# Counting one-hots made group by group from a scalar of each partition, in a graph-layer kernel

## The chip, the cores and the metric
One core of a Trainium2 chip. The time is that of one execution on the device, in microseconds; the number to be predicted is the median over several executions. Engines go by the profile's names: PE (TensorE), DVE (VectorE), ACT (ScalarE), POOL (GpSimd) and SP (SyncE, which only issues transfers here).

## What is computed
6250 nodes with 128 features each, 106250 edges sorted by their target `dst`:

```python
h = relu(layernorm(x))
agg_src  = segment_sum(h[src], dst, num_segments=6250)
agg_edge = segment_sum(edge_attr, dst, num_segments=6250)
out = x + relu(concat([h, agg_src, agg_edge], axis=1) @ W.T + b)
```

## The kernel before
Edges are taken in 69 batches of 1536 and a tail. For `agg_edge`, every batch (an "edge item") has its 12 x 128 edges multiplied with one-hots of their node within a narrow window; ScalarE copies that partial sum (L687), TensorE places it with another one-hot (L1192), and VectorE adds it into `agg` at the batch's first node (L941). For `agg_src` the last 25 batches and the tail are done in the same way with rows of h gathered by GpSimd (L550, 12 gathers to a batch, a ring of three batches). That makes 96 items.

The first 44 batches of `agg_src` are not gathered but counted. The nodes are taken in 804 groups of 5. For each group a product of two one-hots gives a matrix that says how often which source node occurs: the 128 edges of a group lie on the partitions, `key` says which of 49 tiles and 5 nodes an edge belongs to (245 values), `lane` which of the tile's 128 lanes. For each group TensorE multiplies the lanes' one-hot (128 x 128, stationary) with the keys' one-hot (128 x 245, moving). Two groups are a pair and share a PSUM bank (two products, L1248); there are 402 pairs. ScalarE copies the pair's counts as fp16 into `counts` (L695). After 24 pairs (a superblock) TensorE multiplies the counts with h in two fp16 halves, 98 products (`sum_counts`, L1203), strewn over the pairs of the next superblock, and VectorE adds the result (L947).

VectorE makes the one-hots four groups at a time, two pairs, 201 times: `group_keys` (L954) compares 4 x 245 elements and `group_lanes` (L960) 4 x 128. Both are comparisons of two tensors. So that two fp16 elements lie side by side, the groups are interleaved in twos (the innermost dimension of `hot` is the group), and the constant rows `iota_key` and `iota_lane` hold every number twice. `hot` has two buffers: the keys of four groups wait until TensorE has counted the four groups before the last.

The order of work is written out by hand in "ticks", one for each pair and some more. In tick t TensorE does the counting products of pair t, its share of `sum_counts`, the placing product of the item of tick t - 1, and the sums of the item of tick t. VectorE does in tick t: the keys of the next four groups (t even), the one-hots for the item of tick t + 2 (L890 or L902, and L915), the lanes of the four groups, some checks in early ticks, then the addition of the item of tick t - 2 (L941) and of sums (L947), and the end of a final quad (L972, L976). All engines work in program order. `final_products` (L1222 to L1224) of up to four node tiles waits until all additions into them are done.

The addition of an item needs the batch's first node as a register: `base_of` (L928) loads up to four values at a time from `base_i`, and each is held against a lower and an upper bound.

Of the kernel before, what the change touches and what calls it, by code (L numbers as in the profile page):

```python
# [7 lines left out]
F16 = mybir.dt.float16  # L8
# [4 lines left out]
P = 128  # L13
# [7 lines left out]
def build(nc, x, src, dst, edge_attr, w, b, out):  # L21
    nodes, feats = x.shape
# [28 lines left out]
    KEYW = TILES * GN  # L51
    HB = 4
# [57 lines left out]
    for n, (_, i) in enumerate(sorted(low + high)):  # L110
        t = FIRST_ITEM + n * (PAIRS - FIRST_ITEM - 3) // (FULL + 1)
        while t in ITEM_AT:
            t += 1
        ITEM_AT[t] = ("e", i)
# [45 lines left out]
    for n, q in sorted((needed(q), q) for q in range(NQ)):  # L160
        t = ADD_TICK[n] + 1
# [17 lines left out]
    with ctx:  # L179
        def sb(name, shape, dt=F32):  # L180
            return ctx.enter_context(nc.sbuf_tensor(name, shape, dt))
# [4 lines left out]
        def sem(name):  # L186
            return ctx.enter_context(nc.semaphore(name))
# [7 lines left out]
        counts = [counts_all[:, s, :].rearrange("p (a n) -> p a n", a=TILES) for s in range(2)]  # L195
        edge_rows = sb("edge_rows", [P, 2, J, KK, P])
        gathered = sb("gathered", [P, GR, JK, 2, P], F16)
        hot = sb("hot", [P, 2, 2, KEYW + P, 2], F16)
        iota_key = sb("iota_key", [P, KEYW, 2], F16)
        iota_lane = sb("iota_lane", [P, P, 2], F16)  # L200
        key = sb("key", [P, GPAD], F16)
        lane = sb("lane", [P, GPAD], F16)
        rel = sb("rel", [P, JK, FULL])
# [15 lines left out]
        iota = sb("iota", [P, 512])  # L219
# [22 lines left out]
        start = sb("start", [P, GCH])  # L242
# [64 lines left out]
        cnt = banks[4:6]  # L307
# [62 lines left out]
        s_hot = sem("group_onehots_ready")  # L370
# [344 lines left out]
        def _(dve):  # L715
            steps = [0]

            def then(ins):
                steps[0] += 1
                ins.then_inc(s_dve, 1)  # L720
                dve.wait_ge(s_dve, steps[0])
# [9 lines left out]
            nc.vector.tensor_copy(first_node[:, :], first_node_i[:, :])  # L731
            nc.vector.tensor_copy(mod32, mod32_i)
            nc.vector.tensor_copy(bound[:, :], bound_i[:, :])
            then(nc.vector.tensor_copy(iota_lane[:, :, :], iota[:, 0:P].unsqueeze(2).broadcast_to([P, P, 2])))

            def find_tiles():

# [32 lines left out]
            def statistics(c):  # L770
                dve.wait_ge(s_x[c], 16 if c < CHUNKS - 1 else 32)
                for t in range(CT):
                    last = nc.vector.bn_stats(stats[:, t, :], hx[:, c * CT + t, :])
                then(last)
                for t in range(CT):
                    last = nc.vector.bn_aggr(mv[:, c * CT + t, :], stats[:, t, :])
                last.then_inc(s_var, 1)
                dve.wait_ge(s_var, c + 1)
# [141 lines left out]
            def base_of(kind, i):  # L920

                if i == FULL:
                    return nc.values_load(tail_lo[0:1, 0:1], engines=DVE_ENGINE, min_val=0, max_val=nodes - 1)
                region = (kind, i >= COUNT_BATCHES)
                if i not in bases.setdefault(region, {}):
                    bases[region].clear()
                    n = min(4, (FULL if i >= COUNT_BATCHES else COUNT_BATCHES) - i)
                    _, got = nc.values_load_multi_w_load_instructions(base_i[0:1, i:i + n], engines=DVE_ENGINE, min_val=0,  # L928
                                                                      max_val=nodes - 1)
                    for k in range(n):  # L930
                        bases[region][i + k] = got[k]
                return bases[region][i]
# [16 lines left out]
            def group_keys(m):  # L949
                if m * HB == P:  # L950
                    dve.wait_ge(s_keyc, 6)
                if m >= 2:
                    dve.wait_ge(s_cnt, 2 * (m - 1))
                nc.vector.tensor_tensor(  # L954
                    hot[:, m % 2, :, 0:KEYW, :],
                    key[:, m * HB:(m + 1) * HB].rearrange("p (q g) -> p q g", g=2).unsqueeze(2).broadcast_to([P, 2, KEYW, 2]),
                    iota_key[:, :, :].unsqueeze(1).broadcast_to([P, 2, KEYW, 2]), ALU.is_equal)

            def group_lanes(m):
                nc.vector.tensor_tensor(  # L960
                    hot[:, m % 2, :, KEYW:KEYW + P, :],
                    lane[:, m * HB:(m + 1) * HB].rearrange("p (q g) -> p q g", g=2).unsqueeze(2).broadcast_to([P, 2, P, 2]),
                    iota_lane[:, :, :].unsqueeze(1).broadcast_to([P, 2, P, 2]), ALU.is_equal).then_inc(s_hot, 1)

            def finish(n):

# [13 lines left out]
            index_tiles()  # L980
            scales(0)
            statistics(1)
            nc.vector.tensor_copy(iota_key[:, :, :], iota[:, 0:KEYW].unsqueeze(2).broadcast_to([P, KEYW, 2]))
            for c in range(1, CHUNKS):
                if c + 1 < CHUNKS:
                    statistics(c + 1)
# [14 lines left out]
            for t in range(TICKS):  # L1001
                counted = t < PAIRS and t % 2 == 0 and t // 2 + 1 < HOTS
                if counted:
                    group_keys(t // 2 + 1)
# [83 lines left out]
        def _(pe):  # L1088
            pe.wait_ge(s_const, 3)
            pe.wait_ge(s_later, 1)  # L1090
            for g in range(GCH):
                for c in range(FTC):
                    rows_ = P if c < FTC - 1 else FTL
                    last = nc.tensor.matmul(made[:, g:g + 1], later[0:rows_, c, g * P:(g + 1) * P], ones16[0:rows_, :],
                                            start=(c == 0), stop=(c == FTC - 1))
# [16 lines left out]
            def turn_rel():  # L1112
                pe.wait_ge(s_rel, 1)
                pe.wait_ge(s_idx, 1)
                pe.wait_ge(s_keyc, 2)
                by_jk = rows[0:FULL, :].rearrange("n (j p k) -> n j k p", j=J, k=KK)
                for jk in range(JK):
                    nc.tensor.transpose(turned_rel(jk), by_jk[:, jk // KK, jk % KK, :], ident[0:FULL, 0:FULL])
                nc.tensor.transpose(turned[1][:, 5 * FULL:6 * FULL], spread[0:FULL, :], ident[0:FULL, 0:FULL])
                nc.tensor.matmul(turned[1][0:1, 6 * FULL:7 * FULL], lo[0:FULL, 0:1], ident[0:FULL, 0:FULL], start=True,  # L1120
                                 stop=True).then_inc(s_relT, 1)

            def turn_h(k):
                c, (t0, t1) = k // 2, HALVES[k % 2]
                pe.wait_ge(s_y, c + 1)
                if k >= 3:
                    pe.wait_ge(s_hTc, k - 2)
                for t in range(t0, t1):
                    last = nc.tensor.transpose(hbank[k % 3][:, (t - t0) * P:(t - t0 + 1) * P], hx[:, c * CT + t, :], ident[:, :])  # L1129
                last.then_inc(s_hT, 1)  # L1130
# [3 lines left out]
            for jk in range(JK):  # L1134
                last = nc.tensor.transpose(sums[0][:, jk * GATHERS:(jk + 1) * GATHERS], by_jk[:, jk // KK, jk % KK, :],  # L1135
                                           ident[0:GATHERS, 0:GATHERS])
# [3 lines left out]
            for c in range(3):  # L1140
                last = nc.tensor.transpose(half[1][:, c * P:(c + 1) * P], w_sb[:, c, :], ident[:, :])
# [99 lines left out]
            for t in range(TICKS):  # L1241
                if t < PAIRS:
                    m, q = divmod(t, 2)
                    pe.wait_ge(s_hot, m + 1)
                    if t >= 2:
                        pe.wait_ge(s_cntc, t - 1)
                    for g in range(2):
                        last = nc.tensor.matmul(cnt[t % 2][:, g * KEYW:(g + 1) * KEYW], hot[:, m % 2, q, KEYW:KEYW + P, g],  # L1248
                                                hot[:, m % 2, q, 0:KEYW, g], start=True, stop=True)
                    last.then_inc(s_cnt, 1)  # L1250
                if t in TURN_AT:
                    turn_h(TURN_AT[t])
                if t == 12:
                    turn_rel()
                if t == 41:
                    turn_keys(1)
                if t == 44:
                    pe.wait_ge(s_keyc, 3)
                    turn_lanes(1, made, 0)
                if t == 48:  # L1260
                    pe.wait_ge(s_keyc, 4)
                    turn_keys(2)
                if t == 51:
                    pe.wait_ge(s_keyc, 5)
                    turn_lanes(2, made, 0)
                if t == 71:
                    pe.wait_ge(s_wrong, 1)
                    nc.tensor.matmul(made[0:1, 0:3], ones[:, :], wrong[:, :], start=True, stop=True).then_inc(s_wrongT, 1)
                if t in SUM_AT:
                    sum_counts(*SUM_AT[t])  # L1270
                if t == AHEAD:
                    last_products_ahead()
                if t - 1 in ITEM_AT:
                    place_item(NUMBER[ITEM_AT[t - 1]])
                if t in ITEM_AT:
                    kind, i = ITEM_AT[t]
                    if kind == "e":
                        sum_edges(i)
                    else:
                        sum_gathered(i)  # L1280
                if t in FINAL_AT:
                    final_products(f)
                    f += 1
# [45 lines left out]
```

## Time and profile before

| | us |
|---|---|
| median of 3 runs | 492.54 (492.04 to 493.48) |
| the profiled execution | 493.72 |
| its span | 491.9 |
| PE busy | 426.4 (87%) |
| DVE busy | 350.6 (71%) |
| POOL busy | 347.5 (71%) |
| ACT busy | 302.1 (61%) |

The span is that of the instructions of one execution taken with the profiler; the execution's own time is a little longer. Busy times are the time in which an engine had at least one instruction under way. Up to about 50 us the kernel loads, normalizes and finds the groups' edges; from about 53 to 470 us it counts, gathers and sums; the rest is the last superblock and the last outputs. The granted clock of PE is 0.98 of full speed over the span.

### The profile page before, as it was taken

The page shows a single profiled execution, that of the slowest core. Times are in us where ns is not written, and L with a number is a line of the kernel's source. Part 1 is how long each engine was busy: PE and PEld are TensorE (multiplying, and loading weights), DVE is VectorE, ACT ScalarE, POOL GpSimd, SP SyncE. Part 2 cuts the span into 40 slices and gives each one's busy share as a digit, 9 for nine tenths or more (in the row PEclk, how much of TensorE's full clock was granted, in tenths as well). Part 3 has the DMA queues.
Part 4 walks back from the last instruction along what each step waited for, and adds up shares of the span by engine and source line. Part 5 has one row for each costly group of instructions (what it writes and reads, how often), then busy time and mean ns, then how long its engine had stood idle before and what let it go on. Part 6 is the DMA issues. An engine that isn't in the chain of part 4 may idle for free.

```text
span 491.9 us, 14023 instructions
## 1 busy us (share of the span) xinstructions
PE 426.4 (87%) x5370; PEld 351.6 (71%) x5370; DVE 350.6 (71%) x941; ACT 302.1 (61%) x597; POOL 347.5 (71%) x340
## 2 busy tenths in 40 slices
PE   1005777799899999999999999999999999998995
PEld 1005535578688878887887788878887888887894
DVE  6994767797876877677777767777778678766611
ACT  8859874366875676466655755666567456664510
POOL 2647688777777877777777777777777777777700
PEclk9999958799999999999999999999999999999999
DMA  9876314456667676776776768767777686765211
GB/s 233 207 218 174 83 43 134 143 167 200 181 210 225 197 209 213 216 221 192 234 202 202 196 207 246 215 183 229 214 203 233 174 259 200 226 193 152 57 49 29
DMA packets 74555, 90.61 MB, mean 184 GB/s; under 512 B 7719, under 2 KB 69224, under 8 KB 74487
## 3 DMA queue, kind: packets, MB, share of 16 engines
q1 hardware_dynamic: 63767, 68.47, 46.2%
q0 software_dynamic: 10720, 21.20, 16.3%
q8 instruction: 46, 0.75, 0.6%
q14 instruction: 22, 0.18, 0.1%
HBM read 83.24 MB, written 6.40 MB: 182 GB/s over the span
## 4 chain that ended last, share of the span: by engine, by line
PE 68%; POOL 9%; DVE 8%; issue 5%; ACT 5%; DMA 3%; DVEq 1%; SPq 0%; ACTq 0%
PE bank L1203 27%; PE bank L1248 16%; PE bank L1164 10%; POOL gathered L550 8%; PE bank L1192 4%; PE bank L1222 2%; PE bank L1224 2%; PE bank L1179 2%; PE bank L1223 2%; ACT hx L625 2%; DVE hot L954 2%; ACT counts L695 2%; DMA counts<-in_dst,at_tile_i 1%; POOL counts L550 1%; PE bank L1129 1%
## 5 line engine op out<-in xcount | busy, mean ns | idle before, releaser
L550 POOL DMA_INDIRECT gathered<-h_dram,idx x300 | 314.7, 1049 | 92.4 <-issue 92.1
L695 ACT CAST counts<-bank 128x490 f16<-128x490 f32 x402 | 228.1, 575 | 97.6 <-PE bank L1248 87.5
L1203 PE MATMUL bank<-counts,h 128*128 128x240 f16 (+1 forms) x1666 | 223.9, 265 | 0.0
L1203 PEld LDWEIGHTS bank<-counts,h 128*128 128x128 f16 x1666 | 160.0, 97 | 14.8
L1248 PE MATMUL bank<-hot 128*128 128x245 f16 x804 | 157.7, 279 | 14.8 <-DVE hot L960 7.3
L954 DVE TENSOR_TENSOR hot<-key,iota_key 128x980 f16<-128x980 f16 x201 | 133.5, 664 | 34.1 <-PE bank L1248 31.9
L1248 PEld LDWEIGHTS bank<-hot 128*128 128x128 f16 x804 | 69.1, 101 | 48.2 <-issue 24.4
L960 DVE TENSOR_TENSOR hot<-lane,iota_lane 128x512 f16<-128x512 f16 x201 | 84.4, 420 | 0.0
L941 DVE TENSOR_TENSOR agg<-agg,bank 128x104 f32 x96 | 25.0, 261 | 64.1 <-PE bank L1192 52.8
L687 ACT COPY part<-bank 128x128 f32<-128x128 f32 x96 | 25.4, 265 | 66.8 <-PE bank L1164 46.0
L1164 PE MATMUL bank<-edge_rows,onehot 128*32 128x128 f32 x1662 | 61.6, 281 | 0.0
L1164 PEld LDWEIGHTS bank<-edge_rows,onehot 128*32 128x32 f32 x1662 | 42.4, 111 | 13.6 <-issue 12.6
L1192 PE MATMUL bank<-place,part 128*128 128x104 f32 x188 | 36.8, 278 | 3.5 <-issue 2.7
L890 DVE TENSOR_TENSOR onehot<-rel,iota 128x384 f32<-128x384 f32 x69 | 38.3, 555 | 0.0
L1192 PEld LDWEIGHTS bank<-place,part 128*128 128x128 f32 x188 | 28.6, 192 | 8.2 <-issue 4.3
L915 DVE TENSOR_TENSOR place<-iota,shift_in 128x104 f32<-128x104 f32 x94 | 24.4, 260 | 0.0
L625 ACT ACTIVATE hx<-hx,shift,rstd 128x128 f32<-128x128 f32 x49 | 19.5, 479 | 7.6 <-DVE shift L784 7.6
L972 DVE TENSOR_TENSOR bank<-bank,b_all 128x512 f32<-128x512 f32 (+2 forms) x13 | 8.4, 648 | 22.1 <-PE bank L1224 22.1
L1135 PE MATMUL bank<-ident,counts 25*128 25x25 f32 x12 | 1.6, 286 | 24.6 <-POOL counts L569 24.6
L1224 PE MATMUL bank<-wT,agg 128*128 128x128 f32 x98 | 18.9, 276 | 0.6 <-DVE counts L976 0.6
L1135 PEld LDWEIGHTS bank<-ident,counts 25*128 25x128 f32 x12 | 1.4, 205 | 24.7 <-POOL counts L569 24.7
L1222 PE MATMUL bank<-wT,hx 128*128 128x128 f32 x94 | 18.8, 282 | 0.0
(140 smaller groups left out, 279.3 us busy)
## 6 DMA issues: line engine op xcount, KB each, us to landing
edge_rows<-in_edge_attr SPq DMA_DIRECT2D x69, 768.0 KB
gathered<-h_dram,idx POOLq DMA_INDIRECT x300
x_ring<-in_x SPq DMA_DIRECT2D x11, 256.0 KB
result<-x_ring SPq DMA_DIRECT2D x11, 256.0 KB, 2.5
hx<-in_x SPq DMA_DIRECT2D x6, 448.0 KB, 6.8
h_dram<-h SPq DMA_DIRECT2D x6, 448.0 KB
agg<-in_dst SPq DMA_DIRECT2D x1, 414.0 KB
gathered<-in_dst SPq DMA_DIRECT2D x1, 384.0 KB
```

The costliest lines, as they stand in the source:

```text
L550: pool.indirect_dma_start(out=dest, out_offset=None, in_=table, in_offset=bass.IndirectOffsetOnAxis(ap=index, axis=0)).then_inc(done, 16)
L625: last = nc.scalar.activation(hx[:, t, :], hx[:, t, :], ACT.Identity, bias=shift[:, t:t + 1], scale=rstd[:, t:t + 1])
L695: nc.scalar.copy(counts[s % 2][:, :, 2 * GN * n:2 * GN * (n + 1)], cnt[t % 2][:, 0:2 * KEYW].rearrange("p (n a) -> p a n", a=TILES)).then_ ...
L890: nc.vector.tensor_tensor(onehot[:, e % 2, :, :], rel[:, :, i:i + 1].broadcast_to([P, JK, W1]), iota[:, 0:W1].unsqueeze(1).broadcast_to([P ...
L954: nc.vector.tensor_tensor(hot[:, m % 2, :, 0:KEYW, :], key[:, m * HB:(m + 1) * HB].rearrange("p (q g) -> p q g", g=2).unsqueeze(2).broadca ...
L960: nc.vector.tensor_tensor(hot[:, m % 2, :, KEYW:KEYW + P, :], lane[:, m * HB:(m + 1) * HB].rearrange("p (q g) -> p q g", g=2).unsqueeze(2) ...
L1164: last = nc.tensor.matmul(sum1[n % 2][W1 * j:W1 * (j + 1), 0:P], onehot[0:rows_, e % 2, j * KK + k, :], edge_rows[0:rows_, e % 2, j, k, :] ...
L1192: nc.tensor.matmul(placed_sum[:, 0:W2], part[0:rows_, n % 2, :], to, start=True, stop=True).then_inc(s_i2, 1)
L1203: last = nc.tensor.matmul(sums[s % 2][:, 0:SB_SIZE[s] * GN], h16[:, n // 2, n % 2, :], counts[s % 2][:, n // 2, 0:SB_SIZE[s] * GN], start= ...
L1222: nc.tensor.matmul(o, hx[:, t, :], wT[:, 0, :], start=True, stop=False)
L1224: last = nc.tensor.matmul(o, agg[:, 1, t * P:(t + 1) * P], wT[:, 1, :], start=False, stop=(n != NQ - 1 or t == q1 - 1))
L1248: last = nc.tensor.matmul(cnt[t % 2][:, g * KEYW:(g + 1) * KEYW], hot[:, m % 2, q, KEYW:KEYW + P, g], hot[:, m % 2, q, 0:KEYW, g], start=T ...
```

## The change
The one-hots of the four groups are made by eight instructions, each of which compares a constant row (one number per element, not two) with one scalar in each partition: a column of `key` or `lane`. `hot` is laid out group by group, and so the counting products read rows without a step. The loads of first nodes no longer hold the values against bounds.

```diff
-        hot = sb("hot", [P, 2, 2, KEYW + P, 2], F16)
-        iota_key = sb("iota_key", [P, KEYW, 2], F16)
-        iota_lane = sb("iota_lane", [P, P, 2], F16)
+        hot = sb("hot", [P, 2, HB, KEYW + P], F16)
+        iota_key = sb("iota_key", [P, KEYW], F16)
+        iota_lane = sb("iota_lane", [P, P], F16)
...
                     _, got = nc.values_load_multi_w_load_instructions(base_i[0:1, i:i + n], engines=DVE_ENGINE, min_val=0,
-                                                                      max_val=nodes - 1)
+                                                                      max_val=nodes - 1, skip_runtime_bounds_check_because="dst holds nodes, from 0 to nodes - 1")
...
-                nc.vector.tensor_tensor(
-                    hot[:, m % 2, :, 0:KEYW, :],
-                    key[:, m * HB:(m + 1) * HB].rearrange("p (q g) -> p q g", g=2).unsqueeze(2).broadcast_to([P, 2, KEYW, 2]),
-                    iota_key[:, :, :].unsqueeze(1).broadcast_to([P, 2, KEYW, 2]), ALU.is_equal)
+                for g in range(HB):
+                    nc.vector.tensor_scalar(hot[:, m % 2, g, 0:KEYW], iota_key[:, :], key[:, m * HB + g:m * HB + g + 1], None, ALU.is_equal)
...
-                nc.vector.tensor_tensor(
-                    hot[:, m % 2, :, KEYW:KEYW + P, :],
-                    lane[:, m * HB:(m + 1) * HB].rearrange("p (q g) -> p q g", g=2).unsqueeze(2).broadcast_to([P, 2, P, 2]),
-                    iota_lane[:, :, :].unsqueeze(1).broadcast_to([P, 2, P, 2]), ALU.is_equal).then_inc(s_hot, 1)
+                for g in range(HB):
+                    last = nc.vector.tensor_scalar(hot[:, m % 2, g, KEYW:KEYW + P], iota_lane[:, :], lane[:, m * HB + g:m * HB + g + 1], None,
+                                                   ALU.is_equal)
+                last.then_inc(s_hot, 1)
...
-                        last = nc.tensor.matmul(cnt[t % 2][:, g * KEYW:(g + 1) * KEYW], hot[:, m % 2, q, KEYW:KEYW + P, g],
-                                                hot[:, m % 2, q, 0:KEYW, g], start=True, stop=True)
+                        last = nc.tensor.matmul(cnt[t % 2][:, g * KEYW:(g + 1) * KEYW], hot[:, m % 2, 2 * q + g, KEYW:KEYW + P],
+                                                hot[:, m % 2, 2 * q + g, 0:KEYW], start=True, stop=True)
```

The two copies that make `iota_lane` and `iota_key` (L734, L983) are half as long accordingly.

## Rows read from the trace of the kernel before
**Rows 1.** The page: busy time by engine, and the chain that ended last.
```profile
PE 426.4 (87%) x5370; PEld 351.6 (71%) x5370; DVE 350.6 (71%) x941; ACT 302.1 (61%) x597; POOL 347.5 (71%) x340
...
PE 68%; POOL 9%; DVE 8%; issue 5%; ACT 5%; DMA 3%; DVEq 1%; SPq 0%; ACTq 0%
```
**Rows 2.** Busy time by stretch; the columns are named in the first line.
```profile
core 0: us, PE busy (x) PEld busy (x) DVE busy (x) ACT busy (x) POOL busy (x), PEclk, DMA share, GB/s
60.00:100.00 40.00, 29.67 (x261) 19.35 (x261) 29.52 (x79) 20.04 (x41) 31.73 (x28) 0.74 0.37 106
...
180.00:220.00 40.00, 39.34 (x505) 33.06 (x506) 28.55 (x71) 22.72 (x45) 30.55 (x32) 1.00 0.72 214
...
sum 400.00, PE 382.04 PEld 312.93 DVE 298.37 ACT 246.87 POOL 310.04; mean PE 38.20 PEld 31.29 DVE 29.84 ACT 24.69 POOL 31.00
```
**Rows 3.** Waits from 60 to 460 us: total, times, longest.
```profile
DVE agg L941 <- PE bank L1192: 40.2, 40, 1.7
DVE hot L954 <- PE bank L1248: 28.9, 52, 2.1
...
DVE bank L972 <- PE bank L1224: 17.0, 10, 2.3
...
DVE agg L941 <- issue: 10.5, 11, 1.7
```
**Rows 4.** GpSimd's gathers: the page's group, the line's durations, one in the timeline.
```profile
L550 POOL DMA_INDIRECT gathered<-h_dram,idx x300 | 314.7, 1049 | 92.4 <-issue 92.1
...
L550 POOL DMA_INDIRECT gathered<-h_dram,idx x300: 940/945/2683, 53.3 to 458.2; - x150
...
61.28 2.68 POOL L550 DMA_INDIRECT gathered<-h_dram,idx  x1 [0.30 <-issue]
```
**Rows 5.** Timeline of VectorE, 60 to 64 us: start, duration.
```profile
60.33 0.66 DVE L954 TENSOR_TENSOR hot<-key,iota_key 128x980 f16<-128x980 f16 x1
60.91 0.41 DVE L960 TENSOR_TENSOR hot<-lane,iota_lane 128x512 f16<-128x512 f16 x1
61.24 0.66 DVE L954 TENSOR_TENSOR hot<-key,iota_key 128x980 f16<-128x980 f16 x1
```
**Rows 6.** Busy time and count of L954 by stretch.
```profile
60.00:100.00 40.00, 11.59 (x18) 0.74 0.37 106
100.00:420.00 320.00, 103.94 (x157) 1.00 0.70 208
420.00:460.00 40.00, 12.61 (x19) 1.00 0.64 187
```
**Rows 7.** Durations of line 871, whose scalar is a constant.
```profile
L871 DVE TENSOR_SCALAR x_ring<-key x1: 364/364/364, 122.7 to 122.7; 128x804 f16<-128x804 f16 x1
```
**Rows 8.** Groups of VectorE: busy us, mean ns of one, idle before.
```profile
L741 DVE TENSOR_SCALAR h<-gathered,firsts 128x896 f16<-128x896 f32 x7 | 4.3, 679 | 0.0
L776 DVE BATCH_NORM_AGGREGATE mv<-stats 128x2 f32<-128x6 f32 x49 | 4.0, 153 | 0.2
...
L796 DVE TENSOR_SCALAR counts<-counts,first_node 128x128 f32<-128x128 int32 x7 | 1.5, 279 | 0.5 <-DMA counts<-in_dst,at_tile_i 0.5
```
**Rows 9.** Timeline of VectorE in the prologue: start, time from first start to last end.
```profile
7.87 1.87 DVE L741 TENSOR_SCALAR h<-gathered,firsts 128x896 f16<-128x896 f32 x3
...
26.98 1.26 DVE L796 TENSOR_SCALAR counts<-counts,first_node 128x128 f32<-128x128 int32 x6
```
**Rows 10.** Loads of first nodes: durations at L928, then VectorE's timeline behind one.
```profile
L928 DVEq FUSED_REGOPS  x94: 183/183/206, 78.0 to 466.0; - x94
L928 DVEq SEQ_ASSERT  x94: 23/23/36, 78.2 to 466.2; - x94
...
261.61 0.27 DVE L941 TENSOR_TENSOR agg<-agg,bank 128x104 f32 x1 [0.97 <-issue]
```
**Rows 11.** Timeline of TensorE, 250.4 to 251.4 us.
```profile
250.28 0.38 PE L1248 MATMUL bank<-hot 128*128 128x245 f16 x2
250.50 0.67 PE L1203 MATMUL bank<-counts,h 128*128 128x240 f16 x5
251.01 0.38 PE L1248 MATMUL bank<-hot 128*128 128x245 f16 x2
```

More of the change, by code:

```diff
@@ L733, in _ @@
             nc.vector.tensor_copy(bound[:, :], bound_i[:, :])
-            then(nc.vector.tensor_copy(iota_lane[:, :, :], iota[:, 0:P].unsqueeze(2).broadcast_to([P, P, 2])))
+            then(nc.vector.tensor_copy(iota_lane[:, :], iota[:, 0:P]))
             def find_tiles():
@@ L982, in _ @@
             statistics(1)
-            nc.vector.tensor_copy(iota_key[:, :, :], iota[:, 0:KEYW].unsqueeze(2).broadcast_to([P, KEYW, 2]))
+            nc.vector.tensor_copy(iota_key[:, :], iota[:, 0:KEYW])
             for c in range(1, CHUNKS):
```

## The prediction
> **What bounds the kernel now.** I first read the page's busy line and the shares of the chain that ended last [rows 1]: TensorE is busy 87% of the span and holds 68% of the chain. An average hides stages, so the second view is busy time by stretch [rows 2]. From 60 to 460 us, where the counting runs, TensorE is busy 382.0 of 400 us, and in a middle stretch 39.3 of 40: there it is the bound, with nothing to give. VectorE is busy 298.4 of the same 400 us, so it idles 101.6 us. The third view is what VectorE waits for in that stage [rows 3]: for the placing product L1192, 40.2 us; for a counting product, before it makes keys, 28.9 us; for the final products L1224, 17.0 us; and 10.5 us of "issue". It waits for TensorE, hardly ever the other way round. The fourth is GpSimd [rows 4]: its gathers run one behind the other (median 945 ns, mean 1049, some 0.3 us of idle before each) from 53 to 458 us, and take most of its 9% of the chain. So the kernel has a bound (TensorE), a near-bound (GpSimd), and an engine with a quarter of its time free (VectorE). The edit lies on that third engine. The question is whether the quarter is enough.
>
> **What a group of four costs VectorE now.** Back to back, L954 starts at 60.33, L960 at 60.91, the next L954 at 61.24 [rows 5]. The two instructions occupy 0.58 + 0.33 = 0.91 us of VectorE, less than their durations of 0.66 + 0.41, since the end of each lies under the next. The 980 elements at two per cycle of 0.96 GHz take 0.51 us, the 512 take 0.27: 70 and 60 ns are left as the fixed cost of an instruction in a run. There are 201 groups, and 18 + 157 + 19 = 194 of their key instructions between 60 and 460 us [rows 6].
>
> **What it costs after.** Two tensor_tensor become eight tensor_scalar, each with its scalar read from a tile (a column of key or lane). I need a streaming rate and a fixed cost.
> Rate: the only fp16-to-fp16 tensor_scalar of the trace is L871, 804 elements in 364 ns [rows 7]. At two per cycle the elements alone would take 419 ns, so it ran at four: 209 ns, and 155 ns for the two ends of a lone instruction (L954 has the same 0.15: 0.66 - 0.51). At four per cycle 245 elements take 64 ns and 128 take 33 ns.
> Fixed cost: L871's scalar is a constant. Two lines have a scalar from a tile and stand back to back; their durations are in [rows 8], their spacing in [rows 9]. L741: three in 1.87 us, each of 0.68, so (1.87 - 0.68) / 2 = 0.596 us apart; 896 fp32 elements at two per cycle are 467 ns; 129 ns stay. L796: six in 1.26 us, each of 0.28, so 0.196 apart; 128 elements at two per cycle are 67 ns; again 129 ns. An instruction without such a scalar costs less: 49 of L776 are busy 4.0 us, 0.08 us each, elements and all [rows 8]. So a scalar out of a tile adds some 60 ns, and a run does not hide them. The bounds are 70 ns (L954) and 129 ns (L741, L796). I take 129: these rows are the same operation with the same kind of operand.
> Per group: 4 x (64 + 129) + 4 x (33 + 129) = 772 + 648 = 1.42 us, against 0.91: **0.51 us more**. With the lower bound it is 4 x 134 + 4 x 103 = 0.95 us, 0.04 more.
> The Trainium skill speaks otherwise: "VectorE: DVE Perf Modes", section on the TRN2 errata, gives an SBUF-to-SBUF instruction 58 cycles plus its elements over the mode's factor. By that the old pair is 862 cycles and the eight are 837, so the change would save 27 ns a group. L741 and L796 do not agree with it: 129 ns where 58 cycles are 60.
>
> **The rest of the edit.** The loads of first nodes: of each value the trace shows a register operation of 183 ns and an assert of 23 ns, 94 times; four values in a row held VectorE's queue so long that the addition at 261.61 came after 0.97 us of "issue" [rows 10]. In all that is the 10.5 us in 11 waits [rows 3]. While VectorE has time to spare they cost nothing, since TensorE is the bound; once VectorE is full, each of some 25 loads would cost up to that 0.97 us, and the change takes this away. So it keeps a loss from growing, and I count it at zero.
> The two constant rows are half as long to make: once each, under 0.4 us in the prologue, where VectorE is not what ends last: 0.
> TensorE's counting products read hot without the step of two. Now L1248 starts at 250.28 and L1203 two products later at 250.50: 0.110 each for 245 columns; five L1203 of 240 columns then take 0.51: 0.102 [rows 11]. Scaled to 245 columns that is 0.104, so the step may cost 6 ns: 804 x 6 = 4.8 us at most, nothing at least. It counts only while TensorE is the bound. I take 0.
>
> **The sum, for 60 to 460 us.** VectorE needs 298.4 + 194 x 0.51 = 397.3 us of 400. Its free quarter is used up to the last 3 us, and some waits cannot be filled:
> - L972 waits for final products, which themselves wait for a VectorE addition. Nobody can work ahead of this handshake: 17.0 us stay [rows 3].
> - From 60 to 100 us VectorE idles 10.5 of 40 us [rows 2], in turns with TensorE and ScalarE. hot has two buffers, so VectorE is one group ahead at most. I let half stay, 5 us.
> - There is an item in every fourth pair or so. A group without one is about 4 x 0.110 + 8.2 x 0.102 = 1.28 us of TensorE (98 products of sum_counts to 24 pairs) but 1.42 of VectorE; a group with an item is longer on TensorE. With one group between them they level out only in part: I put 5 us.
> Total 397.3 + 27 = 424 us against 400: +24. Seven groups lie outside the stage, half of their 3.6 us on the path: +2. The profiled execution took 493.7 us (span 491.9), so 520; the median of the runs is 1.2 us under it: **518 us**. Late next are the counting products, which then wait for one-hots, and what follows them in TensorE's order: copies, placing, additions.
> Bounds of this case: if the waits fill but for a few us, 499; if TensorE and VectorE take turns for half of the 0.51 us in every group (0.26 x 201 = 52), 546.
>
> **Rivals.**
> - *Hidden after all* (0.08): VectorE fits its 397 us into 400 with hardly a wait, 493 to 499 us. For it: 101.6 us of idle are there. Against: the handshakes above.
> - *No price for the scalar* (0.09), on the other side: in a run the reading of the scalar is hidden, and a group costs 0.95 us. VectorE keeps its slack, TensorE stays the bound, and its plain reads decide: 492.5 - 4.8 = 488 us if they help, 492.5 if not. It needs the eight instructions to take under 1.0 us. Against it: L741 and L796. By the skill's formula above it is this case that comes.
> - *The odd length* (0.08): no row has 245 elements. At two per cycle they take 128 ns, 64 more, 0.26 us more per group; VectorE needs 397 + 50 = 447 us, with 27 of waits 474: 568 us.
> - *GpSimd becomes the bound* (0.05): one gather took 2.68 us, at 61.28, while L954 and L960 followed one another without a gap [rows 4, 5], three times the median. If runs of eight hold each gather up by 0.35 us more, 300 gathers end 105 us later: near 597 us. Against it: half of all take 945 ns beside the same neighbours, and shorter instructions end sooner. The Trainium skill has it as a rule ("SBUF — State Buffer", section on the two separate sides): a VectorE instruction in a two-port mode locks the port pair that it shares with GpSimd and keeps it from writing descriptors. The trace agrees in kind with its 2.68 us, though beside instructions with two inputs.
> - *All of it on the path* (0.04): 201 x 0.51 = 103, 595 us. Only if VectorE already set the pace everywhere; it idles too much for that.
> - *The likeliest* (0.66): 518, its own range 499 to 546.
>
> **How the numbers follow.** 0.3% (1.5 us) is about what a measurement of this kernel tells from no change. Faster: 0.05 of the free-scalar case. Same: its other 0.04 and 0.02 of the hidden case. Slower: all the rest, 0.89. The range leaves out the free-scalar case below (0.09), and above it GpSimd, the full path and a little of the odd length (0.11): 493 to 568.
>
> **What the profile after would show.** Right: eight TENSOR_SCALAR per group, some 0.193 and 0.162 us apart; VectorE busy over 95% of the counting stage; TensorE down from 96% of it to near 90%, L1248 waiting for hot; VectorE's waits for L1192 and L1248 mostly gone, for L1224 still there; no assert at the loads; gathers still at a mean of some 1.05 us. Wrong: spacings near 0.13 and 0.10 us (no price), near 0.26 for keys (odd length), gathers at a mean over 1.2 us (GpSimd), or TensorE still at 96% (hidden).

## The result, and the profile after

The changed kernel takes 521.78 us (median of 4 runs, 520.94 to 522.76) against 493.0 us (492.04 to 493.48): a ratio of 1.059, with 95% between 1.0566 and 1.0613, so 28.8 us slower. The forecast was 518 us in a range of 493 to 568; the likeliest case's own range was 499 to 546.

The page of the changed kernel, busy time and chain, answers to [rows 1]:

```profile
PE 427.8 (82%) x5370; PEld 350.0 (67%) x5370; DVE 452.4 (87%) x2147; ACT 302.7 (58%) x597; POOL 336.8 (65%) x340
...
DVE 52%; PE 37%; ACT 4%; issue 4%; DMA 1%; DVEq 1%; SPq 0%; ACTq 0%
DVE hot L955 19%; DVE hot L959 16%; PE bank L1201 13%; PE bank L1246 8%; PE bank L1162 6%; DVE onehot L890 4%; ACT hx L625 3%; PE bank L1220 2%; DVE place L915 2%; PE bank L1190 2%; PE bank L1222 2%; PE bank L1221 2%; DVE agg L941 2%; DVE onehot L902 2%; PE bank L1177 1%
```

TensorE's busy time has hardly moved, 426.4 to 427.8 us. VectorE's has grown from 350.6 to 452.4, by 101.8 us, and more than half of the chain is now VectorE's, which had 8% of it: 35% of the span are the one-hots L955 (keys) and L959 (lanes) alone. Busy time by stretch, as in [rows 2]:

```profile
core 0: us, PE busy (x) PEld busy (x) DVE busy (x) ACT busy (x) POOL busy (x), PEclk, DMA share, GB/s
60.00:100.00 40.00, 28.97 (x251) 18.89 (x252) 34.72 (x165) 18.66 (x38) 31.16 (x30) 0.70 0.35 103
180.00:220.00 40.00, 36.10 (x477) 29.54 (x474) 35.73 (x175) 22.91 (x47) 30.55 (x32) 1.00 0.67 203
...
60.00:490.00 430.00, 386.93 (x4984) 314.69 (x4985) 397.58 (x1908) 248.74 (x489) 303.78 (x297) 0.97 0.61 182
```

The stage is now some 430 us long: its 430 us hold 776 key instructions, four for each of the 194 groups that the 400 us held before. In it VectorE is busy 397.6 us (92%) and TensorE 386.9 (90%, it was 96%). The waits in this stretch, as in [rows 3]:

```profile
PEld bank L1246 <- DVE hot L959: 59.0, 85, 3.4
...
PE bank L1246 <- DVE hot L959: 34.0, 53, 3.1
...
DVE bank L970 <- PE bank L1222: 12.5, 10, 2.3
...
DVE hot L955 <- PE bank L1246: 10.2, 17, 1.7
...
DVE agg L941 <- PE bank L1190: 3.9, 8, 0.7
```

The direction has turned. TensorE waits for one-hots, 34 us. In the whole run, the kernel before and then the changed one, the counting products' own group says the same (after the second bar: idle before them, and what ended it):

```profile
L1248 PE MATMUL bank<-hot 128*128 128x245 f16 x804 | 157.7, 279 | 14.8 <-DVE hot L960 7.3
L1246 PE MATMUL bank<-hot 128*128 128x245 f16 x804 | 154.5, 277 | 40.6 <-DVE hot L959 35.6
```

VectorE's waits for the placing product have gone from 40.2 to 3.9 us and those before keys from 28.9 to 10.2. Those for final products stay, 12.5 after 17.0. Where the time lies is seen from the counting products; this is their line in the kernel before, then in the changed one (durations least, median and most, then the first and last start):

```profile
L1248 PE MATMUL bank<-hot x804: 269/273/414, 52.9 to 469.5; 128*128 128x245 f16 x161
```

```profile
L1246 PE MATMUL bank<-hot x804: 265/268/413, 51.4 to 497.0; 128*128 128x245 f16 x161
```

From the first to the last product it is 416.6 us before and 445.6 after, 29 us more. Ahead of them 1.5 us are gained, and behind the last product the run takes 0.5 us more. The timelines of VectorE and TensorE in a middle stretch of the changed kernel answer to [rows 5] and [rows 11]:

```profile
250.69 0.94 DVE L955 TENSOR_SCALAR hot<-iota_key,key 128x245 f16<-128x245 f16 x4
251.47 0.73 DVE L959 TENSOR_SCALAR hot<-iota_lane,lane 128x128 f16<-128x128 f16 x4
252.12 0.87 DVE L955 TENSOR_SCALAR hot<-iota_key,key 128x245 f16<-128x245 f16 x4
```

```profile
253.37 0.37 PE L1246 MATMUL bank<-hot 128*128 128x245 f16 x2
253.58 0.68 PE L1201 MATMUL bank<-counts,h 128*128 128x240 f16 x5
```

Four keys take 251.47 - 250.69 = 0.78 us, 0.195 each, and four lanes 0.65, 0.163 each: 1.43 us per group of four. The counting products are 0.105 us apart, no longer 0.110. At the loads (L928) only the 25 loads themselves are left, without register operation or assert [rows 10]. GpSimd's gathers, as in [rows 4], have become a little shorter:

```profile
L550 POOL DMA_INDIRECT gathered<-h_dram,idx x300 | 304.6, 1015 | 101.9 <-issue 89.4 <-PE bank L1177 11.8 <-PE bank L1162 0.6
```

GpSimd itself now waits 11.8 us for TensorE, so it is not what ends last.

### The profile page after: what moved, and what is told of

Read it like the earlier page. It is cut to its first block, busy times and chain, and to the rows that moved or that the text cites. A ratio compares the mean times of both kernels' runs of the same rounds, so it can differ in the third digit from the quotient of the medians.

```text
span 519.9 us, 15041 instructions
## 1 busy us (share of the span) xinstructions
PE 427.8 (82%) x5370; PEld 350.0 (67%) x5370; DVE 452.4 (87%) x2147; ACT 302.7 (58%) x597; POOL 336.8 (65%) x340
## 4 chain that ended last, share of the span: by engine, by line
DVE 52%; PE 37%; ACT 4%; issue 4%; DMA 1%; DVEq 1%; SPq 0%; ACTq 0%
DVE hot L955 19%; DVE hot L959 16%; PE bank L1201 13%; PE bank L1246 8%; PE bank L1162 6%; DVE onehot L890 4%; ACT hx L625 3%; PE bank L1220 2%; DVE place L915 2%; PE bank L1190 2%; PE bank L1222 2%; PE bank L1221 2%; DVE agg L941 2%; DVE onehot L902 2%; PE bank L1177 1%
## 5 line engine op out<-in xcount | busy, mean ns | idle before, releaser
L550 POOL DMA_INDIRECT gathered<-h_dram,idx x300 | 304.6, 1015 | 101.9 <-issue 89.4
L955 DVE TENSOR_SCALAR hot<-iota_key,key 128x245 f16<-128x245 f16 x804 | 181.2, 301 | 10.6 <-PE bank L1246 10.2
L1246 PE MATMUL bank<-hot 128*128 128x245 f16 x804 | 154.5, 277 | 40.6 <-DVE hot L959 35.6
L1201 PEld LDWEIGHTS bank<-counts,h 128*128 128x128 f16 x1666 | 161.8, 98 | 9.8
L959 DVE TENSOR_SCALAR hot<-iota_lane,lane 128x128 f16<-128x128 f16 x804 | 158.0, 275 | 0.0
L1246 PEld LDWEIGHTS bank<-hot 128*128 128x128 f16 x804 | 66.1, 101 | 81.5 <-DVE hot L959 61.9
L1162 PEld LDWEIGHTS bank<-edge_rows,onehot 128*32 128x32 f32 x1662 | 42.4, 111 | 13.5 <-issue 12.5
L1190 PEld LDWEIGHTS bank<-place,part 128*128 128x128 f32 x188 | 28.7, 193 | 8.6 <-issue 4.2
L1222 PE MATMUL bank<-wT,agg 128*128 128x128 f32 x98 | 18.9, 276 | 0.6 <-DVE counts L974 0.6
L1221 PE MATMUL bank<-wT,agg 128*128 128x128 f32 x94 | 18.2, 275 | 0.0
```

Of the source, the lines that this page charges most:

```text
L550: pool.indirect_dma_start(out=dest, out_offset=None, in_=table, in_offset=bass.IndirectOffsetOnAxis(ap=index, axis=0)).then_inc(done, 16)
L955: nc.vector.tensor_scalar(hot[:, m % 2, g, 0:KEYW], iota_key[:, :], key[:, m * HB + g:m * HB + g + 1], None, ALU.is_equal)
L959: last = nc.vector.tensor_scalar(hot[:, m % 2, g, KEYW:KEYW + P], iota_lane[:, :], lane[:, m * HB + g:m * HB + g + 1], None, ALU.is_equal)
L1162: last = nc.tensor.matmul(sum1[n % 2][W1 * j:W1 * (j + 1), 0:P], onehot[0:rows_, e % 2, j * KK + k, :], edge_rows[0:rows_, e % 2, j, k, :] ...
L1190: nc.tensor.matmul(placed_sum[:, 0:W2], part[0:rows_, n % 2, :], to, start=True, stop=True).then_inc(s_i2, 1)
L1201: last = nc.tensor.matmul(sums[s % 2][:, 0:SB_SIZE[s] * GN], h16[:, n // 2, n % 2, :], counts[s % 2][:, n // 2, 0:SB_SIZE[s] * GN], start= ...
```

## The experiments

All times are medians beside runs of the kernel before on the same chip, with the ratio and its 95% interval. The kernel before was at 492.07 us for the first four experiments, 493.63 for the next four, 493.46 for the last four. Theory: what counts is how much of VectorE's time a group of four takes; the change adds 0.51 us because a scalar out of a tile costs 60 ns in each of eight instructions. Rivals: eight instructions or their two-port mode cost something besides; VectorE and GpSimd's gathers hold each other up; the loads matter.

**e1_bounds_back**, the comparisons at the loads back in the changed kernel.

```diff
-                 max_val=nodes - 1, skip_runtime_bounds_check_because="dst holds nodes, from 0 to nodes - 1")
+                 max_val=nodes - 1)
```

> The changed kernel with the comparisons at the loads of first nodes put back. If VectorE is now what sets the pace, the register work of some 25 loads (up to 0.97 us each in the trace of before) no longer lies in idle time: 24 us at most, about 10 us slower than the changed kernel (532 us) if half of it meets a full queue. Rival: loads never matter, 522 us.

526.67 us, ratio 1.0703 (1.0652 to 1.0754). The changed kernel's interval ends at 1.0613, so the comparisons at the loads do cost once VectorE is full: 34.6 - 28.8 = 5.8 us, less than the 10 expected.

**e2_loads_alone**, the load edit alone in the kernel before.

```diff
-                 max_val=nodes - 1)
+                 max_val=nodes - 1, skip_runtime_bounds_check_because="dst holds nodes, from 0 to nodes - 1")
```

> The kernel before with the load edit alone. TensorE sets the pace and VectorE has 100 us to spare, so 10.5 us of VectorE's issue idle go and the time stays within 0.3% of 493 us. Rival: the loads held up additions that TensorE waited for, then up to 10 us faster, 483 us.

492.24 us, ratio 0.9997 (0.9967 to 1.0028): no change, the 10.5 us of "issue" lay in time that VectorE had to spare. This kernel takes as long as the kernel before, but its chain is mostly GpSimd's, which had 9% of it there:

```profile
POOL 64%; issue 19%; PE 8%; DVE 5%; ACT 2%; DMA 1%; SPq 0%; DVEq 0%
```

So TensorE's work and the row of gathers seem to end almost together, and a small thing decides which of them the chain follows. That matters for e3.

**e3_constant_scalar**, constants in place of the tile's scalars in the changed kernel.

```diff
-    nc.vector.tensor_scalar(hot[:, m % 2, g, 0:KEYW], iota_key[:, :], key[:, m * HB + g:m * HB + g + 1], None, ALU.is_equal)
+    nc.vector.tensor_scalar(hot[:, m % 2, g, 0:KEYW], iota_key[:, :], 7.0, None, ALU.is_equal)
...
-    last = nc.vector.tensor_scalar(hot[:, m % 2, g, KEYW:KEYW + P], iota_lane[:, :], lane[:, m * HB + g:m * HB + g + 1], None,
+    last = nc.vector.tensor_scalar(hot[:, m % 2, g, KEYW:KEYW + P], iota_lane[:, :], 7.0, None,
```

> The changed kernel with the constant 7.0 in place of the scalar out of key or lane (the counts are then not those of the edges; all instructions, sizes and waits stay). If the 60 ns of a tile's scalar are the cost, spacings fall from 194 and 162 ns to about 134 and 103, a group costs 0.95 us, TensorE sets the pace again with products 5 ns shorter, and the time is 487 to 493 us. Rival, that eight instructions or their two-port mode in themselves are the cost: it stays above 510 us.

502.47 us, ratio 1.0187 (1.0127 to 1.0247). Half of this was expected. VectorE's timeline has the spacings:

```profile
251.30 0.62 DVE L955 TENSOR_SCALAR hot<-iota_key 128x245 f16<-128x245 f16 x4
251.83 0.52 DVE L959 TENSOR_SCALAR hot<-iota_lane 128x128 f16<-128x128 f16 x4
```

0.53 us for four keys, 0.133 each, against 0.195 with the tile's scalar; the lanes go from 0.163 to 0.102 (medians over the trace are 133 and 102 ns). The tile's scalar is 0.06 us of each instruction, as worked out from L741 and L796. The time was expected at 487 to 493 us. It came down by 19 us only, and stayed 10 us above the kernel before. Its page's chain, and the waits and the gathers of the whole run, say why:

```profile
POOL 41%; PE 25%; issue 14%; DVE 10%; ACT 5%; DMA 3%; DVEq 0%; SPq 0%; ACTq 0%
POOL gathered L550 41%; PE bank L1201 10%; PE bank L1246 6%; PE bank L1162 3%; ACT hx L625 3%; DMA gathered<-h_dram,idx 2%; DVE hot L955 2%; PE bank L1190 1%; DVE hot L959 1%; ACT counts L695 1%; PE bank L1222 1%; PE bank L1220 1%; DVE h L741 1%; DVE stats L773 1%; PE bank L1221 1%
...
PE bank L1177 <- DMA gathered<-h_dram,idx: 12.5, 5, 5.0
...
L550 POOL DMA_INDIRECT gathered<-h_dram,idx x300 | 324.0, 1080 | 91.7 <-issue 91.1 <-PE bank L1162 0.6
```

A gather takes 1080 ns on the mean, 31 more than before: 300 x 31 = 9 us on a row of gathers that never pauses, and TensorE waits 12.5 us for what they bring. Here GpSimd is the bound. e9 tests that.

**e4_before_plus_half**, one more VectorE instruction per group in the kernel before.

```diff
             def group_lanes(m):
+                nc.vector.tensor_reduce(spare[:, m % 32:m % 32 + 1], iota[:, 0:424], AX, ALU.add)
```

> The kernel before with one more VectorE instruction per group of four: a sum over 424 fp32 elements, one input, about 0.51 us, whose result nobody uses. If the time after is a matter of VectorE's occupancy alone, this adds what the change added and some more, since here the comparisons at the loads are still there and TensorE's products keep their step: 522 to 540 us. Rival, that gathers and two-port instructions holding each other up make a good part of the change's 29 us: under 512 us.

522.36 us, ratio 1.0615 (1.0566 to 1.0665). The added instruction takes 0.50 us of VectorE, and the intervals of the two ratios lie over each other (1.0566 to 1.0665 here, 1.0566 to 1.0613 for the changed kernel), although this kernel has two-tensor comparisons, the interleaved layout and one instruction more per group, not six. It still has the comparisons at the loads, so its nearest counterpart is e1, which is 34.6 us over the kernel before where e4 is 30.3.

```profile
250.97 0.59 DVE L961 TENSOR_REDUCE spare<-iota 128x1 f32<-128x424 f32 x1
251.47 0.42 DVE L962 TENSOR_TENSOR hot<-lane,iota_lane 128x512 f16<-128x512 f16 x1
...
L551 POOL DMA_INDIRECT gathered<-h_dram,idx x300 | 326.6, 1089 | 92.1 <-issue 91.7
```

Its gathers are longer too, 1089 ns on the mean, but TensorE never waits for them here; it waits 28.7 us for one-hots.

**e5_keys_by_scalar** and **e6_lanes_by_scalar**: each half of the change, with the load edit; `hot` is split in two tiles. The tiles of e5 (plain keys, interleaved lanes), then those of e6 (plain lanes, interleaved keys); the instructions that write and read them change accordingly.

```diff
-        hot = sb("hot", [P, 2, HB, KEYW + P], F16)
+        hot_key = sb("hot_key", [P, 2, HB, KEYW], F16)
+        hot_lane = sb("hot_lane", [P, 2, 2, P, 2], F16)
```

```diff
-        hot = sb("hot", [P, 2, HB, KEYW + P], F16)
...
+        hot_lane = sb("hot_lane", [P, 2, HB, P], F16)
+        hot_key = sb("hot_key", [P, 2, 2, KEYW, 2], F16)
```

> Keys by four instructions with a scalar, lanes by one comparison of two tensors as before, loads without comparisons. VectorE: 0.77 + 0.33 = 1.10 us per group, 0.19 more than before, 38 us in all against some 100 us of idle. If occupancy rules, little of it shows: 491 to 498 us. If the step of two cost TensorE its 5 ns in the moving operand, its products are now 105 ns apart and up to 4 us come back. Rival, every added instruction is paid: 493 + 38 = 531 us.

> Lanes by four instructions with a scalar, keys by one comparison as before, loads without comparisons. VectorE: 0.58 + 0.65 = 1.23 us per group, 0.32 more, 64 us in all. By occupancy 363 of 400 us would be used, so 495 to 505 us, more than with the keys alone. If the step of two cost TensorE in the stationary operand, the products are 105 ns apart here and 110 with the keys alone. Rival, every added instruction is paid: 557 us.

Keys alone: 494.06 us, ratio 1.0015 (0.9986 to 1.0044), so 0.19 us per group, 38 us of VectorE in all, is hidden whole. Lanes alone: 511.40 us, ratio 1.0375 (1.0326 to 1.0424), above the expected 495 to 505. Its gathers took 1105 ns on the mean. Successive counting products start 0.105 us apart within a pair with plain keys and 0.112 with plain lanes, so within a pair it is the moving operand's step that TensorE pays for, not the stationary one's.

**e7_before_few_gathers** and **e8_after_few_gathers**: one of twelve gathers per batch, the other rows cleared by GpSimd.

```diff
-                for jk in range(JK):
+                for jk in range(1):
                     gather(gathered[:, g % GR, jk, :, :].rearrange("p a f -> p (a f)"), h_dram, idx[:, jk, g:g + 1], s_gath[g % GR])
...
+            pool.memset(gathered[:, :, :, :, :], 0.0).then_inc(s_zero, 1)
+            pool.wait_ge(s_zero, 2)
```

> The kernel before with one of twelve gathers of each batch (the other rows are zeros; TensorE's work is the same). If TensorE sets the pace, hardly any change: 480 to 493 us, the lower end if waiting for gathers cost something late in the stage.

> The changed kernel with one of twelve gathers of each batch. If occupancy of VectorE is the cause, the distance to the kernel before with as few gathers stays near the change's 29 us (24 to 32). Rival, gathers and two-port instructions hold each other up: the distance falls below 15 us. The trace of the changed kernel shows 6 us of longer spacings at VectorE next to gathers, so I expect some 22 to 28 us.

e7: 494.01 us, ratio 1.0008 (0.9979 to 1.0036); the gathers do not set the time of the kernel before, unless the clearing, which e7 does on top, hides a gain from having few of them. e8: 527.34 us, ratio 1.0685 (1.0636 to 1.0734), a distance of 33.3 us to e7 where 24 to 32 were expected, and more than with all gathers. The clearing is to blame, as the timelines of e8 show (VectorE, then GpSimd):

```profile
51.42 0.73 DVE L961 TENSOR_SCALAR hot<-iota_lane,lane 128x128 f16<-128x128 f16 x4
52.07 8.53 DVE L957 TENSOR_SCALAR hot<-iota_key,key 128x245 f16<-128x245 f16 x4
52.84 8.33 DVE L961 TENSOR_SCALAR hot<-iota_lane,lane 128x128 f16<-128x128 f16 x4
...
52.67 7.85 POOL L574 MEMSET gathered<- 128x9216 f16 x1 [0.68 <-issue]
```

While GpSimd clears, VectorE's one-hots stand still for 8 us: one key instruction takes 7.94 us, one lane instruction 7.79, and the others queue behind them. In e7, beside the same clearing (52.95 to 60.73 us), the comparison of two tensors takes its usual time, and a plain fp32 copy, 0.16 us in e8, does not:

```profile
52.95 7.78 POOL L574 MEMSET gathered<- 128x9216 f16 x1 [0.26 <-issue]
...
57.68 0.67 DVE L956 TENSOR_TENSOR hot<-key,iota_key 128x980 f16<-128x980 f16 x1 [0.34 <-PE bank L1250]
...
58.60 2.15 DVE L753 COPY lo<-agg 69x4 f32<-69x4 f32 x1
```

So e8 is no clean test of the gathers, and e7 not quite; e10 repeats e8 without the clearing. No run repeats e7 so.

**e9_constant_few_gathers**, **e10_after_few_gathers_plain** and **e11_lanes_few_gathers**: e3, the changed kernel and e6 with one gather per batch, which TensorE reads in place of all twelve.

```diff
-                for jk in range(JK):
+                for jk in range(1):
...
-                                                    gathered[0:rows_, g % GR, j * KK + k, a, :], start=(k + a == 0),
+                                                    gathered[0:rows_, g % GR, k if i == FULL else 0, a, :], start=(k + a == 0),
```

> The changed kernel with constant scalars took 502 us where 487 to 493 were expected, and its trace has GpSimd's gathers as 41% of the chain, at a mean of 1080 ns. Here it has one of twelve gathers of each batch, and TensorE reads that one twelve times (the sums are not the reference's). If the gathers alone held it, 487 to 490 us, under the kernel before, since TensorE's products are 5 ns shorter. Rival, that the eight instructions cost something besides their occupancy: it stays near 500 us.

484.97 us, ratio 0.9821 (0.9803 to 0.9840), even below what was expected. Without the row of gathers the eight instructions cost nothing at 0.95 us per group. TensorE is back as the bound, and the stage from 60 to 460 us looks like this:

```profile
60.00:460.00 400.00, 386.28 (x5060) 321.31 (x5061) 307.74 (x1926) 252.03 (x496) 27.35 (x25) 0.98 0.50 151
```

> The changed kernel with one of twelve gathers, read twelve times, and no clearing of the gathered rows; in the earlier run of this kind GpSimd's clearing of them took 7.9 us from 52.7 us on and VectorE's next one-hots stood still beside it. If gathers and two-port instructions hold each other up by little, 517 to 522 us, against 521.8 with all gathers: the 6 us of longer spacings at VectorE come back at most. Rival, that the earlier run's 527 us were something else: 525 or more.

518.06 us, ratio 1.0489 (1.0466 to 1.0511), 24.6 us over the kernel before. So some 4 us of the change's 28.8 us come with the gathers, the rest without them. VectorE is busy 447.6 us here against 452.4 with all gathers. (It is 9 us under e8, from which it differs by the clearing and by the row that TensorE reads.)

> Lanes by scalar and keys by comparison of two tensors, with one of twelve gathers read twelve times. With all gathers it took 511 us where 495 to 505 were expected, gathers at a mean of 1105 ns. If the gathers made up the difference: 498 to 504 us. Rival, that VectorE's occupancy alone makes the 18 us: 508 to 511.

501.45 us, ratio 1.0153 (1.0132 to 1.0174), 8.0 us over the kernel before where e6 was 17.8 over: 10 us of e6's time were its gathers.

**e12_before_plus_third**, e4 with a sum over 248 elements, 0.32 us.

```diff
-                nc.vector.tensor_reduce(spare[:, m % 32:m % 32 + 1], iota[:, 0:424], AX, ALU.add)
+                nc.vector.tensor_reduce(spare[:, m % 32:m % 32 + 1], iota[:, 0:248], AX, ALU.add)
```

> The kernel before with a sum over 248 elements per group of four, 0.32 us, the same occupancy as lanes by scalar adds. If occupancy alone counts, near that kernel's 511 us or a few us more, as the comparisons at the loads are still there. If its two-port instructions made the gathers slower, this one stays under 505 us.

506.04 us, ratio 1.0245 (1.0225 to 1.0266): 12.6 us, between the two answers. Its gathers have the mean of the kernel before:

```profile
L551 POOL DMA_INDIRECT gathered<-h_dram,idx x300 | 314.8, 1049 | 92.1 <-issue 91.1
```

and those of e6, with the same added occupancy, do not:

```profile
L551 POOL DMA_INDIRECT gathered<-h_dram,idx x300 | 331.6, 1105 | 92.1 <-issue 91.2
```

So e6 is longer than e12 for a reason besides its 0.32 us. Its gathers take longer, and so do its one-hots: VectorE is busy 419.6 us in e6, but 409.2 in e11, where only the gathers are fewer, and 409.9 in e12. So with the lanes made by scalar the gathers also take time from VectorE, 10.4 us of busy time here.

Laid side by side, what a group of four adds to VectorE and what the kernel takes longer:

| added per group | kernel | over the kernel before |
|---|---|---|
| 0.04 us | e3 (e9 with few gathers) | +10.4 us (-8.5) |
| 0.19 | e5 | +0.4 |
| 0.32 | e12, with comparisons at the loads | +12.6 |
| 0.32 | e6 (e11 with few gathers) | +17.8 (+8.0) |
| 0.50 | e4, with comparisons at the loads | +30.3 |
| 0.51 | the change (e10 with few gathers) | +28.8 (+24.6) |
| 0.51 | e1, the change with comparisons at the loads | +34.6 |

## Why the prediction was right, and where it was not

**The cost of a group.** Forecast 0.193 and 0.162 us apart, 1.42 us per group; measured 0.195 and 0.163, 1.43 us. e3 takes the tile's scalar away and nothing else, and 0.06 us go from each instruction. VectorE's busy time rose by 101.8 us against 201 x 0.51 = 103. The formula of the Trainium skill's page "VectorE: DVE Perf Modes" (section on the TRN2 errata) would have the eight instructions 25 cycles, some 26 ns, cheaper than the two (the prediction says 27); measured they cost 0.52 us more, so here the measurement decides against it. The odd length of 245 costs nothing: 0.195 - 0.129 leaves 66 ns, four elements per cycle, and that rival falls.

**Where it goes.** "Its free quarter is used up" is what the table shows: 0.19 us per group costs nothing, 0.32 costs 8 to 18 us, 0.50 and 0.51 cost 25 to 35. e4 carries most of the weight: another instruction, of the same length, in the old layout, gives 30.3 us, where e1, with the comparisons at the loads as in e4, gives 34.6. The 4.3 us between them are about what e10 gives to the gathers.

The forecast was 24 us for the stage, with 2 outside; from the first to the last counting product it became 29. The shares were put too high: VectorE is busy 92% of the stage, not over 95%. VectorE idles 430 - 397.6 = 32.4 us in it, where 27 us of waits were put down. From 60 to 100 us it is 40 - 34.7 = 5.3 us for 5. The waits before keys from 100 us on (100 to 490 us) are this line; those for final products and before additions all lie there too:

```profile
DVE hot L955 <- PE bank L1246: 6.7, 14, 0.7
```

The final products take 12.5 us for 17.0. The 5 us for uneven items were too few: waits before keys and before additions are 6.7 + 3.9 = 10.6 us. That is one term that was mis-sized. Another was put at nothing: the gathers hold VectorE up by 452.4 - 447.6 = 4.8 us of busy time (e10). The stage's 397.6 us of VectorE contain this, so their agreement with the 397.3 of the sum is in part luck, and so is the closeness of 518; that the free time of VectorE runs out is not.

**The loads.** Counted at zero, "it keeps a loss from growing": e2 shows the zero and e1 the loss, 5.8 us; the up to 0.97 us per load, some 24 us, was four times too much as a bound.

**TensorE's plain reads.** They came. In the middle stretches that the prediction read it is 5 ns per product; over the whole traces the two products of a pair start 113 ns apart before and 105 after, in the median. In the changed kernel, where TensorE is no longer the bound, they were counted at nothing, and no run takes them alone.

**GpSimd.** The rival that it becomes the bound of the changed kernel fell: the gathers' mean is 1015 ns, less than before, and e10 gives them 4 us of the 28.8. But the "no price for the scalar" rival was priced wrongly. It said 488 to 492.5 us, and 487 to 493 were expected of e3; that kernel, with the price gone, took 502.5. The step that failed is "VectorE keeps its slack, TensorE stays the bound". VectorE did keep it (busy 366.3 us of the span of 501.1), but TensorE did not stay the bound: GpSimd had been named as a near-bound, and 31 ns more per gather were enough to put it on the path. e9 shows that with few gathers the rival's case is real, at 485 us, 3 us below its lower end. The plain reads explain a part, 804 x 8 ns = 6.4 us where 4.8 were put down; the rest, some 2 us, is not explained.

**Open.** Why gathers take 1080 and 1105 ns on the mean in e3 and e6, 1047 in e5 and 1015 in the changed kernel is not shown; it does not follow VectorE's occupancy, since e12 with as much as e6 has 1049. Nor does it need the new instructions: e4 without a single one has 1089, and the longest gather of e12, 2.97 us at 390.5 us, runs beside comparisons of two tensors and one sum. So the gather of 2.68 us in the kernel before, which the prediction set beside the lock of a port pair, is not shown to be a case of that lock. What the gathers cost the kernel before is open by as much as the clearing in e7 costs.

## What to carry to other kernels

Before cutting one long VectorE instruction into several that stream faster, price the fixed part of each in a run, and price it from rows with the same kind of operand: here a scalar out of a tile made it 129 ns where a constant has 70, which was more than the faster streaming won. An engine's idle quarter can be spent in part for nothing, but the price begins before it is used up: here somewhere between 0.19 and 0.32 us of the 0.5 us per group. And a second near-bound engine has to be priced in every case, those that look harmless too. Whether an added cost is a matter of occupancy can be tested as in e4: add an instruction of the same length that does nothing else to the kernel before.

## What the runs showed that was not expected

A GpSimd memset of 7.85 us held two tensor_scalar instructions of VectorE (fp16, one input), a key and a lane, and with them all that stood behind. In e7 it held a small fp32 copy until it was done, while comparisons of two tensors ran beside it at 0.67 us. The Trainium skill states such a lock of the port pair ("SBUF — State Buffer", section on the two separate sides), for two-port modes always and for two inputs only against a GpSimd operation that reads SBUF; a memset reads nothing, and the trace agrees on both. The kernel with the clearing is 9 us slower (e8 against e10).

Gathers seem to do the same in small: in the changed kernel the median of L955 is 279 ns and its mean 301, in e10 without most gathers the mean is 282, and that run is 4 us faster. In e6 against e11 the mean of a lane instruction is 285 against 253 ns. That the lock is the cause here is not shown.
